# Ranking, gathering and pooling of eight image pairs taken pair by pair, a ring of 24 experts, and selects split by parity

**Profiler page.** The page is one execution under the profiler, slowest core; times in us unless marked ns, Lnnn a source line. Parts: engine busy times, 40 slices in busy tenths (PEclk is TensorE's granted clock), DMA queues, the critical chain, the costliest instruction groups (busy, mean ns, idle before and its releaser), DMA issues. The chain is left out here.

```text
span 3925.8 us, 155775 instructions
## 1 busy us (share of the span) xinstructions
PE 3656.8 (93%) x52174; PEld 2832.0 (72%) x52174; DVE 3407.1 (87%) x11826; ACT 3403.6 (87%) x7059; POOL 3089.5 (79%) x3747
## 2 busy tenths in 40 slices
PE   8999999999999999999999999999999999993261
PEld 6777777777777777777777777777777777772151
DVE  7889888888889888888888988888888988887795
ACT  7999999999999999999999999999999999992120
POOL 6888888888888888888888888888888888875527
PEclk9999999999999999999999999999999999997585
DMA  4555555555555555555555555555555555563261
GB/s 131 156 152 152 150 156 151 151 151 151 155 152 151 152 155 150 152 152 153 153 152 153 152 152 151 154 154 151 152 152 154 151 151 152 155 185 94 82 219 38
DMA packets 372004, 581.93 MB, mean 148 GB/s; under 512 B 88688, under 2 KB 91312, under 8 KB 371952
## 3 DMA queue, kind: packets, MB, share of 16 engines
q1 hardware_dynamic: 366576, 572.43, 51.2%
q0 software_dynamic: 4096, 8.32, 0.7%
q10 hardware_dynamic: 1280, 0.53, 0.1%
HBM read 173.05 MB, written 138.94 MB: 79 GB/s over the span
## 5 line engine op out<-in xcount | busy, mean ns | idle before, releaser
L325 POOL TENSOR_SCALAR tn<-arena_a,rstd,nmr 128x128 f32<-128x128 f32 x2048 | 898.2, 454 | 404.1 <-DVE nmr L624 401.5
L502 ACT ACTIVATE arena_b<-arena_d,nmr,rstd 128x128 f32<-128x128 f32 x2048 | 845.0, 488 | 45.0 <-DVE nmr L624 44.9
L349 POOL TENSOR_TENSOR rstd<-vareps,minus_half 128x8 f32<-128x8 f32 (+1 forms) x521 | 848.4, 1628 | 12.9 <-DVE vareps L655 12.8
L337 POOL TENSOR_TENSOR arena_a<-arena_d,bp_sb 128x512 f32<-128x512 f32 x512 | 655.1, 1279 | 59.4 <-POOL tn L325 10.1
L356 POOL TENSOR_TENSOR arena_c<-arena_c,rc 128x512 f32<-128x512 f32 x512 | 538.7, 1052 | 182.0 <-DVE rc L709 181.9
L601 DVE TENSOR_TENSOR arena_a<-bank,arena_a 128x512 f32<-128x512 f32 x512 | 350.7, 685 | 366.6 <-PE bank L453 364.7
L419 PE MATMUL bank<-arena_b,w_sb 128*128 128x512 f32 x1024 | 577.6, 646 | 0.9 <-ACT arena_b L521 0.9
L412 PE MATMUL bank<-arena_b,arena_c 128*32 128x128 f32 x16384 | 542.2, 273 | 11.7 <-DMA arena_b<-arena_c 11.6
L398 PE MATMUL bank<-arena_a,arena_b 128*32 128x128 f32 x16384 | 541.2, 273 | 2.3 <-ACT bank L525 1.8
L453 PE MATMUL bank<-wp_sb,oT 128*128 128x128 f32 x4096 | 541.4, 275 | 0.5
L446 PE MATMUL bank<-w_sb,arena_b 128*128 128x128 f32 x4096 | 541.0, 275 | 0.0
(11 more groups left out here) (130 smaller groups left out, 6831.0 us busy)
## 6 DMA issues: line engine op xcount, KB each, us to landing
arena_d<-in_x SPq DMA_DIRECT2D x512, 256.0 KB, 2.8
arena_a<-arena_b SPq DMA_DIRECT2D x2048, 64.0 KB, 2.3
arena_b<-arena_c SPq DMA_DIRECT2D x2048, 64.0 KB, 2.0
out<-arena_a SPq DMA_DIRECT2D x512, 256.0 KB, 2.9
w1r<-in_L_ffn_weight SPq DMA_DIRECT2D x64, 256.0 KB, 6.1
w2r<-in_L_ffn_weight SPq DMA_DIRECT2D x64, 256.0 KB, 5.0
arena_a<-out,toku POOLq DMA_INDIRECT x64, 2.5
out<-arena_a,put_u POOLq DMA_INDIRECT x64, 2.3
```

The source lines that it names most:

```text
L325: ins = pool.tensor_scalar(tn[k][:, C * j:C * j + C], t[:, C * j:C * j + C], rstd[i][:, 4 + j:5 + j], nmr[i][:, 4 + j:5 + j], ALU.mult, AL ...
L337: pool.tensor_tensor(b, xin[(u - XT) % 4].rearrange("p (j c) -> p j c", j=J), bp_sb[:, :].unsqueeze(1).to_broadcast([P, J, C]), ALU.add)\
L349: pool.tensor_tensor(rstd[i][:, lo:hi], vareps[i][:, lo:hi], minus_half[:, lo:hi], ALU.pow)\
L502: ins = nc.scalar.activation(xn[i][:, C * j:C * j + C], xin[(u - XN) % 4][:, C * j:C * j + C], ACT.Identity, bias=nmr[i][:, j:j + 1], scal ...
```

**Starting point.**

| | before |
|---|---|
| median of three runs | 3927.52 us |
| profiled execution | 3927.53 us |
| its span in the trace | 3925.8 us |
| mean granted TensorE clock | 0.968 |
| PE busy | 3656.8 us (93%) |
| DVE busy | 3407.1 us (87%) |
| ACT busy | 3403.6 us (87%) |
| POOL busy | 3089.5 us (79%) |
| `w1r` and `w2r` loads | 64 each of 256 KB |
| `arena_a<-out,toku` gathers, `out<-arena_a,put_u` scatters | 64 each |

**Reference program.**

```python
x = x + conv_ref(ln(x), w_qkv, w_proj, b_proj)          # window attention, 4x4 windows
t = x.reshape(16, 16384, 128)
xn = ln(t)
logits = einsum('bsd,ed->bse', xn, gate_w) + gate_b     # 64 experts
probs  = softmax(logits, axis=1)                        # over the tokens of an image
vals, idx = top_k(probs.transpose(0, 2, 1), 8)          # 8 tokens per image and expert
gathered = xn[idx]                                      # 16 x 8 x 64 rows of 128
pooled = einsum('bked,bke->bed', gathered, topv)
h   = gelu(einsum('ebd,edh->ebh', [pooled, 1], weight1), approximate=False)   # 128 -> 512
o   = einsum('ebh,eho->ebo', [h, 1], weight2)           # 512 -> 128
out = t.at[idx].add(o * topv)                           # a token picked twice gets both
```

**Patch.** The work of the tail is reordered and partly rebuilt. The candidates of each pair are moved, ranked, gathered, normalised and pooled on their own. The weight ring has 24 slots, of which 16 lie in two arenas of the first block and are loaded once that block has done with them. Token rows hold 512 numbers, the 64 experts of one image at 8 ranks, where they held 1024 of both images. `find_first` is replaced by one product with a triangle and 16 small matmuls (`count_first`), read by `places`.

```diff
-    RING = 16
+    HOME = 8
+    RING = 24
@@ first block, SyncE, last 16 steps
-                    sp.dma_start(w1r[:, e, :], weight1[e, 0:C, :]).then_inc(w1_loaded[e], 16)
-                    sp.dma_start(w2r[:, e, :], ...).then_inc(w2_loaded[e], 16)
+                    if e < HOME:
+                        load_w1(sp, e)
+                        load_w2(sp, e)
+                sp.wait_ge(scored, NBLK)
+                for e in range(HOME, HOME + 8):
+                    load_w1(sp, e)
+                sp.wait_ge(pv_done, NBLK)
+                for e in range(HOME, HOME + 8):
+                    load_w2(sp, e)
+                sp.wait_ge(v_done, NBLK)
+                for e in range(HOME + 8, RING):
+                    load_w2(sp, e)
+                sp.wait_ge(tn_ready, NBLK)
                 for i in range(8):
                     sp.wait_ge(stored[i], 16 * (NBLK // 8))
+                for e in range(HOME + 8, RING):
+                    load_w1(sp, e)
@@ tail, SyncE
-                for par in range(2):
-                    for hf in range(2):
-                        sp.dma_start(cand[64 * par:64 * par + 64, :, hf, :], ...).then_inc(cands_moved, 16)
+                for b in range(PAIRS):
+                    move_cand(sp, b)          # 4 DMAs; waits for cand_used of the pair before
@@ tail, GpSimd
                 for b in range(PAIRS):
-                    gather(b)
-                    if b == 4:
-                        rstd_of(0)
-                    if b == 6:
-                        rstd_of(1)
-                rstd_of(2)
-                rstd_of(3)
+                    for k in range(K8):
+                        gather(pool, b, k)
+                    if b:
+                        rstd_of_pair(pool, b - 1)
+                rstd_of_pair(pool, PAIRS - 1)
@@ tail, VectorE: the matrix of a pair
+                    rows = tok_rows[b % 4]                      # 512 wide
                     for k in range(K8):
                         n = K8 * b + k
-                        dst = wsel[:, b, :] if k == 0 else hits[:, :]
+                        dst = wsel[:, b, :] if k == 0 else hits
                         keep(dve.tensor_scalar(dst, rows, tokf[:, n:n + 1], top_p[:, n:n + 1],
                                                ALU.is_equal, ALU.mult))
+                        kept(dve)
                         if k:
-                            keep(dve.tensor_tensor(wsel[:, b, :], wsel[:, b, :], hits[:, :], ALU.add))
+                            keep(dve.tensor_tensor(wsel[:, b, :], wsel[:, b, :], hits, ALU.add))
+                    dve.tensor_tensor(first, wsel[:, b, :], tri, ALU.mult).then_inc(wsel_ready, 1)
@@ tail, VectorE: the order
-                select(0)
-                stats(0)
-                find_first(0)
-                pool_rows(0)
-                stats(1)
-                select(1, range(0, 4))
-                pool_rows(1)
-                stats(2)
-                stats(3)
-                pool_rows(2)
-                pool_rows(3)
-                select(1, range(4, K8))
-                find_first(1)
-                for b in range(2, 5):
-                    select(b)
-                    find_first(b)
-                select(5)
+                for b in range(PAIRS):
+                    rank_chunks(dve, b)
+                    find_tops(dve, b)
+                    mark_tops(dve, b)
+                    tokens_of_tops(dve, b)
+                    weigh_chunks(dve, b)
+                    weigh_tops(dve, b)
+                    if b >= 1:
+                        stats_of_rows(dve, b - 1)
+                        aggregate_stats(dve, b - 1)
+                    if b >= 2:
+                        pool_rows(dve, b - 2)
+                pool_rows(dve, PAIRS - 2)
+                select(0)
+                stats_of_rows(dve, PAIRS - 1)
+                aggregate_stats(dve, PAIRS - 1)
+                pool_rows(dve, PAIRS - 1)
+                for b in range(1, PAIRS):
+                    select(b)
+                    places(b - 1)
                 dve.wait_ge(eo_loaded, 32)
                 dve.tensor_tensor(expert_out[:, :, :], expert_out[:, :, :], ..., ALU.add).then_inc(eo_ready, 1)
-                add_rows(0) ... add_rows(7), with find_first(5), select(6), find_first(6), select(7), find_first(7) between
+                add_rows(0)
+                places(PAIRS - 1)
+                for b in range(1, PAIRS):
+                    add_rows(b)
@@ tail, TensorE, one group of experts
                     expert_rows(g)
                     if g + 1 < NE:
                         turn_hidden(g + 1)
+                    count_first(g)              # waits for wsel_ready of pair g
@@ tail, TensorE, rows to be scattered
-                            ins = pe.matmul(ps_r[q][:, C * k:C * k + C],
-                                            wsel[:, b, P * (4 * q + k):P * (4 * q + k) + P], expert_out[:, b, :], ...)
+                            for par in range(2):
+                                p = slice(64 * par, 64 * par + 64)
+                                ins = pe.matmul(ps_r[q][p, C * k:C * k + C],
+                                                wsel[p, b, 64 * (4 * q + k):64 * (4 * q + k) + 64],
+                                                expert_out[p, b, :], ...)
```

More of the change, by code:

```diff
@@ L127, in metaformer_layer @@
         b2_sb = sb("b2_sb", [P, C])
-        w1r = sb("w1r", [P, RING, HID])
-        w2r = sb("w2r", [P, RING, HID])
+        w1h = sb("w1h", [P, HOME, HID])
+        w2h = sb("w2h", [P, HOME, HID])
+        w1a = arena_a[:, :].rearrange("p (e m) -> p e m", m=HID)
+        w2a = arena_b[:, :].rearrange("p (e m) -> p e m", m=HID)
+        gathered = sb("gathered", [P, 64, C])
+        pooled = sb("pooled", [P, PAIRS * C])
+        onehot = sb("onehot", [P, K8, 64])
+        cand = sb("cand", [P, 2, 4 * KEPT])
+        values = sb("values", [P, 64])
+        iota64 = sb("iota64", [P, 64])
+        tri = sb("tri", [P, 64])
+        top_m = sb("top_m", [P, PAIRS])
+        rel_m = sb("rel_m", [P, PAIRS, 8])
+        chunk_sum = sb("chunk_sum", [P, PAIRS, 8])
+        den = sb("den", [P, PAIRS])
+        rden = sb("rden", [P, PAIRS])
+        top_v = sb("top_v", [P, PAIRS, K8])
+        top_i = sb("top_i", [P, PAIRS, K8], U32)
+        top_f = sb("top_f", [P, 64])
+        top_p = sb("top_p", [P, 64])
+        tokf = sb("tokf", [P, 64])
+        toku = sb("toku", [P, 64], U32)
+        g_raw = sb("g_raw", [P, 64, 6])
+        g_mv = sb("g_mv", [P, 64, 2])
+        g_var = sb("g_var", [P, 64])
+        g_rstd = sb("g_rstd", [P, 64])
+        g_coef = sb("g_coef", [P, 64])
+        g_mean = sb("g_mean", [P, 64])
+        g_off = sb("g_off", [P, PAIRS])
         bank = [ctx.enter_context(nc.psum_tensor(f"bank{i}", [P, 512], F32)) for i in range(8)]
@@ L192, in metaformer_layer @@
         chunk_summed = sem("chunk_summed")
-        w1_loaded = [sem(f"w1_loaded{i}") for i in range(RING)]
-        w2_loaded = [sem(f"w2_loaded{i}") for i in range(RING)]
+        w1_loaded = [sem(f"w1_loaded{i}") for i in range(RING // 2)]
+        w2_loaded = [sem(f"w2_loaded{i}") for i in range(RING // 2)]
         biases_loaded = sem("biases_loaded")
+        iota_ready = sem("iota_ready")
+        tri_ready = sem("tri_ready")
+        cand_moved = sem("cand_moved")
+        cand_used = sem("cand_used")
+        d_step = sem("d_step")
+        m_shift = sem("m_shift")
+        m_exp = sem("m_exp")
+        v_shift = sem("v_shift")
+        v_exp = sem("v_exp")
+        toku_ready = sem("toku_ready")
+        gathers_in = [sem(f"gathers_in{b}") for b in range(PAIRS)]
+        g_var_ready = sem("g_var_ready")
+        g_rstd_ready = sem("g_rstd_ready")
+        pooled_ready = sem("pooled_ready")
         def slots(eng, step):
@@ L208, in slots, with of_pair, w1_slot, w2_slot @@
                 step(n, n % CH, lambda k, n=n: 0 <= n - k < NBLK, n // CH - 2)
+        def of_pair(b):
+            return slice(K8 * b, K8 * b + K8)
+        def w1_slot(e):
+            e = e % RING
+            return w1h[:, e, :] if e < HOME else w1a[:, (e - HOME + 8) % 16, :]
+        def w2_slot(e):
+            e = e % RING
+            return w2h[:, e, :] if e < HOME else w2a[:, e - HOME, :]
+        def load_w1(sp, e):
+            sp.dma_start(w1_slot(e), weight1[e, 0:C, :]).then_inc(w1_loaded[e % RING // 2], 16)
@@ new lines, in load_w2, with move_cand @@
+        def load_w2(sp, e):
+            sp.dma_start(w2_slot(e), weight2[e, 0:HID, :].rearrange("(p a) o -> p (a o)", a=J))\
+              .then_inc(w2_loaded[e % RING // 2], 16)
+        def move_cand(sp, b):
+            sp.wait_ge(chunk_kept, 8 * b + 9)
+            sp.wait_ge(chunk_summed, 16 * b + 17)
+            if b:
+                sp.wait_ge(cand_used, b)
+            for par in range(2):
+                for hf in range(2):
+                    sp.dma_start(cand[64 * par:64 * par + 64, hf, :],
+                                 kept_of_chunk[64 * hf:64 * hf + 64,
```

(215 more changed lines are left out.)

181 lines of the change are left out of this document (15 added, 166 removed).

**Effect.** The kernel needs nearly the same time, 0.22% less.

The kernel after takes 3919.34 us (median of 16 runs, 3916.16 to 3921.34), beside 3927.56 us (16 runs) for the kernel before on the same chips. The ratio is 0.9978, with a 95% interval from 0.9971 to 0.9985: faster by 8 us, where 30.5 us had been forecast. The time lies above the range of 3882 to 3913 us.

The account below looks back on a forecast made before the run. The tail was taken to decide the time, as gathers, experts and scatters in series: 3927.5 + 9 (pooling ends later) - 25 (experts) - 15 (scatters) = 3896.5 us; predicted 3897 us, range 3882 to 3913.

Parts of the forecast that it names:

- Scatters: Tail, from the bias to the last scatter's end: 103 us become 82 plus 5 to the first, saving 15 us.
- Experts: Tail, end of pooling to the bias: 107 us, held by weight loads and selects, become 82, 25 less.
- its 56 and 71: Experts' stretch: 56 us to load the remaining 21 MB, 71 us for seven pairs' select plus places at 10 us each.
- Gathers: Tail, 64 gathers on GpSimd over 98 us: seven small rstd calls replace two large, shrinking it by perhaps 2 us.
- an earlier start by 3 us of ranking: Before the gathers: ranking one pair alone lets the first gather start about 3 us earlier.
- a later one by 2 us of queueing: Before the gathers: 4.2 MB more weights queued ahead of the candidates, 11 us mostly hidden, charged at 2 us.
- `select(0)`: After the last gather: VectorE pools pair 6 (about 4 us) and makes this select (9 us) before pair 7; 12 us added.
- The rival: Gathers: each pair's ranking takes longer than GpSimd's 12 us; at 18 us, 45 us more, 3941 us; chance of slower 0.04.

**Why the prediction was wrong.**

The measured outcome is 8 us faster, 3927.56 to 3919.34 us. Its main cause is that VectorE has nothing left to do beside the scatters but the adds: the scatters' stretch, from the bias on the experts' rows to the end, fell from 113.7 to 97.7 us. The experts' stretch, from the last pooled pairs to that bias, gave 6.1 us of it back, because the change put new matmuls on the chain that paces it and took less off that chain. Ahead of them the shorter gathers and an earlier start gave 10.7 us, and a select moved in front of the last pair took 12.4.

**Scatters, forecast 15 us less: right, 16.0 measured.** All selects are now done before the experts' outputs arrive, and VectorE's busy time behind the bias fell from 62 to 12.5 us. A scatter beside a select took up to 1.80 us (12 of 18 took 1.69 to 1.81) and takes 0.98 us now, one every 1.285 us; the 64 scatters together took 78.7 us and take 62.7, which is the whole of the 16 us. With the kernel before and only the selects cut to one rank in eight, the stretch took 102.8 us, so 10.9 of the 16 us come from the selects themselves. The remaining 5 us stand in the trace of that run as scatters longer than 0.98 us: 4.3 us of them beside `find_first` (1.15 to 2.02 us each), most of the rest beside the rank that was left. No run leaves `find_first` out.

**Experts, forecast 25 us less: wrong, 6.1 us more measured.** This is the step that failed. The prediction took 107 us for a stretch paced by 25 MB of weight loads and by selects that hold up the token rows, so that a ring of 24 and cheaper selects would shorten it to 82 us. (Its 56 us for the 21 MB that remain are 54 at the 392 GB/s it used, and it does not say how 82 follows from its 56 and 71.) Neither paced it. With the 40 loads of the tail left out altogether the stretch took 112.7 us, the same as with them (113.0). In the kernel before, with the selects cut to one rank in eight, it took 104.9 us for 106.9. What did pace it is the order in ScalarE's program: after the experts of every odd group ScalarE copies their output (2.42 us), issues four DMAs (1.80 us) and waits, ahead of that, for the group to end, before it copies hidden rows that have long been ready. TensorE stood idle 15.1 us in three such places before the change and 15.4 us after it. With those copies and DMA issues moved behind the next group's gelu the stretch took 92.7 us and the kernel 3898.85 us. The Trainium skill ("PSUM — Partial Sum Buffer", section "Engine vs sequencer instructions") says that the queues of ScalarE, VectorE and GpSimd are strict FIFO, and that matmuls start and complete in program order; the trace agrees, with 4.70 us in which ScalarE waits for one result while the input of a later instruction, the next group's hidden rows, lies ready (TensorE ended them at 3725.6 us, and ScalarE took them up at 3734.35).

**Where the added 6.1 us come from.** The new counting matmuls take 1.09 us a group, or 1.87 us where TensorE has just idled and its clock has fallen, and they were put behind the wait for ScalarE. There everything that follows is on the path, and at a granted clock of 0.65. In TensorE's timeline those of the first seven groups add 10.0 us, and the hidden and output matmuls take 58.1 us for 53.5, because more of those behind a gap run at the lower clock. Against that the matmuls for the token rows, which are narrower now, take 5.4 us for 10.4, and the waits for `oT`, ScalarE's copies ahead of the output matmuls, are 2.0 us for 5.5. With the counting matmuls of three groups moved ahead of the wait the kernel took 3910.84 us and the stretch 105.0. The prediction had not priced them at all: the change has 16 small matmuls a pair in its program, and they are in no term of the sum.

**Gathers, forecast 2 us less for fewer large rstd calls, an earlier start by 3 us of ranking and a later one by 2 us of queueing: direction right, reasons and sizes off.** The stretch of the 64 gathers took 91.9 us for 98.4. The rstd calls in it gave nothing: two of 4.21 and 5.19 us became six of 1.67. What went is the selects beside the gathers: before the change six gathers in a row had stretched from 0.95 to about 1.8 us beside the first select, and with the kernel before and only its selects cut to one rank in eight the stretch took 91.8 us. Ranking one pair alone gave 2.1 us. The move of the ranking's candidates was not held up by the weights queued ahead of it: from its issue to its first use are 5.4 us, and were 5.4. The first block also ended 2.1 us earlier; no run isolates this, and runs of one kernel differ by as much (3916.16 to 3921.34 us).

**The first pair's select, `select(0)`, ahead of the last pair's pooling, forecast 12 us more: 12.4 measured, in part by luck.** From the last gather to the transposes of the last pooled pairs 23.6 us pass where 11.2 had. The forecast added 4 us for pooling pair 6 and 9 us for the select. Pair 6 was pooled between the last gather and the transposes before the change too (3.6 us in both kernels), so that it adds nothing. The select took 10.4 us and not 9, because its two operations did not halve with the width of the rows (0.81 to 0.55 us, 1.23 to 0.69 us) and the product with the triangle (0.69 us) belongs to it. And VectorE now waits 1.75 us for the last pair's rstd, which the pooling of pair 6 used to cover. The 12.4 us took back more than the 10.7 us gained ahead of them, so that pooling ended 1.7 us later and not 9.

**The rival, a gather stretch paced by VectorE's rankings: did not happen.** A pair took 12.0 us of GpSimd time (the rstd of successive pairs stands at 3647.60, 3659.60 and 3671.55 us), and the tokens of the next pair were ready at 3659.2 us, 2.2 us before GpSimd came to gather them at 3661.45 us: close, but not on the path. From the first gather to the last GpSimd waited for no VectorE result.

The reading that went wrong is one of method. High DMA bandwidth (392 GB/s in a window) and a VectorE that is 96% busy were taken as limits. The waits of TensorE in the same trace named neither: 15.1 of 21.4 us stood against one ScalarE copy.

**What to carry to other kernels.**

Before a deeper ring or a cheaper side computation is priced into a stretch, list what the engine at its centre waits for in that stretch alone; a queue at full bandwidth and an engine at 96% are no bottleneck if nobody waits for them. In an in-order program, work that waits for a late result belongs behind work whose input is ready: moving ScalarE's output copies by one step was worth 20 us here, more than twice the whole change. New small matmuls cost least in a gap that the engine has anyway, and most right behind it.

**What the runs showed of the hardware.**

An indirect scatter of GpSimd took up to 1.80 us beside a select of the kernel before, where it takes 0.98 us alone. The difference of 0.82 us is the length of the select's single-input operation (0.81 us), and its two-input operation of 1.23 us, which ran beside the same scatter, cost nothing. The Trainium skill ("SBUF — State Buffer", section "Who interferes with whom") says that `tensor_scalar` can run in a mode that takes the port pair shared with GpSimd for the whole instruction, while `tensor_tensor` takes only its read side, which the writing of descriptors does not need (the last is marked there as inferred); the rows of the select agree. A VectorE operation with two inputs is not always free, though: with the selects cut to one rank, scatters beside `find_first`, whose operations are `scalar_tensor_tensor` with an accumulator, took 1.15 to 2.02 us.

The idle time of TensorE cost more than its own length. Three gaps of 5.34, 5.03 and 4.99 us stood in the stretch, and taking nearly all of them away (14.6 us) gave 20 us, though a new wait of 3.2 us came in: the matmuls behind a gap ran at a lower granted clock (16 hidden matmuls 3.64 us, and 1.92 us without the gap; windows of 0.65 and 1.00).

Four DMA issues on ScalarE took 1.80 us, and the next activation began 2.23 us after the copies before them had ended (1.74 and 1.87 us at another of the three places).
